# Maxima of two cross attentions added to the score banks by TensorE instead of subtracted by VectorE

## What was changed

Only attentions of kind "plain" (l1x and l3x) change. The maxima of a tile (128 x 16) are transposed by TensorE, negated by ScalarE on the way to SBUF (16 x 128), and added to the scores in their PSUM banks by two matmuls with an indicator of the heads (16 x 1,024). ScalarE's exp then reads PSUM. VectorE's subtraction is gone. Both halves of the next tile's scores are now issued ahead of the transposes.

```diff
--- before.py
+++ after.py
@@ -58,7 +58,7 @@
     "top": per_stage(l0a=2 * T, l1x=2 * T, l2x=T, l3a=2 * T, l3x=2 * T, l3g=T, l3h=T),
     "rden": per_stage(l0a=T, l1x=T, l2a=T, l2x=T, l3a=T, l3x=T, l3g=T, l3h=T),
     "less": per_stage(l0a=2 * T, l0x=T, l0f=1, l2x=T, l3a=2 * T, l3g=T, l3h=T),
-    "exp": per_stage(l0a=2 * T, l0f=1, l1x=2 * T, l2x=T, l3a=2 * T, l3x=2 * T, l3g=T, l3h=T),
+    "exp": per_stage(l0a=2 * T, l0f=1, l2x=T, l3a=2 * T, l3g=T, l3h=T),
     "b_out": per_stage(l0f=1, l1a=1, l2a=1, l2x=1, l3a=1, l3x=1),
 }
 
@@ -193,6 +193,7 @@
         plus_half = sb("plus_half", [P, 1])
         top = [sb(f"top{i}", [P, 16]) for i in range(2)]
         rden = [sb(f"rden{i}", [P, 16]) for i in range(2)]
+        less_top = [sb(f"less_top{i}", [16, P]) for i in range(2)]
 
         def halves(mem):
             return [mem[:, 0:512], mem[:, 512:1024]]
@@ -319,7 +320,7 @@
                 a["q_ready"](pe, t // 4)
             if g == 0:
                 pe.wait_ge(sem["keys_pool"], at(n, "keys_pool", t + 1))
-                fill(pe, f"{n}.s{t}", fulls=2, reads=a["parts"])
+                fill(pe, f"{n}.s{t}", fulls=4 if a["kind"] == "plain" else 2, reads=a["parts"])
             if g == 1 and a["kind"] != "topk":
                 pe.wait_ge(sem["keys_dve"], at(n, "keys_dve", t + 1))
             mem = memory(f"{n}.s{t}")
@@ -328,6 +329,30 @@
                                       a["q"][:, t * P + 64 * b:t * P + 64 * b + 64],
                                       keys[t % 2][:, 8 * g:8 * g + 8, 64 * b:64 * b + 64], start=True, stop=True)
             mm.then_inc(full(f"{n}.s{t}"), 1)
+
+        def top_T_tensor(pe, a, t):
+
+            n = a["n"]
+            pe.wait_ge(sem["top"], at(n, "top", 2 * t + 2))
+            mem = fill(pe, f"{n}.mT{t}", "B")
+            nc.tensor.transpose(mem[0:16, 0:P], top[t % 2][:, :], W("ident")).then_inc(full(f"{n}.mT{t}"), 1)
+
+        def top_T_scalar(act, a, t):
+
+            n = a["n"]
+            if t >= 2:
+                wait_full(act, f"{n}.s{t - 2}", 3)
+            mem = wait_full(act, f"{n}.mT{t}")
+            nc.scalar.mul(less_top[t % 2][:, :], mem[0:16, 0:P], -1.0).then_inc(read(f"{n}.mT{t}"), 1)
+
+        def fold_tensor(pe, a, t):
+
+            n = a["n"]
+            wait_read(pe, f"{n}.mT{t}")
+            mem = memory(f"{n}.s{t}")
+            for g in range(2):
+                nc.tensor.matmul(mem[:, 512 * g:512 * g + 512], less_top[t % 2][:, :], W("heads16")[:, 512 * g:512 * g + 512],
+                                 start=False, stop=True, skip_group_check=True).then_inc(full(f"{n}.s{t}"), 1)
 
         def transposes_tensor(pe, a, t, g):
 
@@ -385,10 +410,15 @@
             if "wv" in a:
                 values_tensor(pe, a["n"] + ".v", a["wv"], xnT)
             whole = a["parts"] == 1
+            plain = a["kind"] == "plain"
+            if plain:
+                top_T_tensor(pe, a, 0)
             for t in range(T + 3):
+                if plain and t < T:
+                    fold_tensor(pe, a, t)
                 if t + 1 < T:
                     scores_tensor(pe, a, t + 1, 0)
-                    if whole:
+                    if whole or plain:
                         scores_tensor(pe, a, t + 1, 1)
                 if a.get("wo") and t >= 3:
                     out_tensor(pe, a, t - 3)
@@ -396,12 +426,14 @@
                     outputs_tensor(pe, a, t - 1)
                 if t < T:
                     transposes_tensor(pe, a, t, 0)
-                if t + 1 < T and not whole:
+                if t + 1 < T and not whole and not plain:
                     scores_tensor(pe, a, t + 1, 1)
                 if t < T:
                     transposes_tensor(pe, a, t, 1)
                 if a.get("wo") and 2 <= t <= T + 1:
                     heads_T_tensor(pe, a, t - 2)
+                if plain and t + 1 < T:
+                    top_T_tensor(pe, a, t + 1)
                 lead(a["next"], "tensor", t - T, pe)
                 lead(a["n"], "tensor", ("step", t), pe)
 
@@ -415,7 +447,7 @@
             src = {}
             for g, cols, hs in parts:
                 mem = wait_full(dve, s, g)
-                if t >= 2:
+                if t >= 2 and kind != "plain":
                     wait_full(dve, f"{n}.t{t - 2}", g)
                 pr = prob[t % 2][:, cols]
                 src[g] = pr
@@ -427,17 +459,14 @@
                                                    in1=rel_bias[:, cols], op0=ALU.mult, op1=ALU.add).then_inc(read(s), 1)
                 else:
                     src[g] = mem[:, cols]
-            if t >= 2:
+            if t >= 2 and kind == "plain":
+                wait_full(dve, f"{n}.mT{t - 2}")
+            elif t >= 2:
                 a["less_done"](dve, t - 2, 1)
             for g, cols, hs in parts:
                 if kind != "plain":
                     wait_read(dve, s, g)
                 nc.vector.tensor_reduce(top[t % 2][:, hs], three(src[g]), AX, ALU.max).then_inc(sem["top"], 1)
-            if kind == "plain":
-                for g, cols, hs in parts:
-                    dve.wait_ge(sem["top"], at(n, "top", 2 * t + g + 1))
-                    tb = top[t % 2][:, hs].rearrange("p (h o) -> p h o", o=1).broadcast_to([P, 8, SEQ])
-                    nc.vector.tensor_tensor(three(prob[t % 2][:, cols]), three(src[g]), tb, ALU.subtract).then_inc(read(s), 1)
 
         def less_pool(pool, a, t):
 
@@ -515,10 +544,10 @@
             w = 1024 // a["parts"]
             cols = slice(w * g, w * g + w)
             a["less_done"](act, t, g)
-            if a["kind"] == "unit":
+            if a["kind"] in ("unit", "plain"):
                 if t >= 2:
                     wait_full(act, f"{n}.t{t - 2}", g)
-                mem = wait_full(act, f"{n}.s{t}", g)
+                mem = wait_full(act, f"{n}.s{t}", g + 2 if a["kind"] == "plain" else g)
                 nc.scalar.activation(prob[t % 2][:, cols], mem[:, cols], ACT.Exp, scale=a["scale"]).then_inc(read(f"{n}.s{t}"), 1)
             else:
                 nc.scalar.activation(prob[t % 2][:, cols], prob[t % 2][:, cols], ACT.Exp,
@@ -526,6 +555,8 @@
 
         def attention_scalar(act, a):
             n = a["n"]
+            if a["kind"] == "plain":
+                top_T_scalar(act, a, 0)
             for t in range(T + 3):
                 if a.get("copy") and t == 0:
                     a["copy"](act, a, 0)
@@ -552,6 +583,8 @@
                           .then_inc(read(f"{n}.ot{u}"), 1)
                     else:
                         nc.scalar.copy(attnT[u % 2][:, :], mem[:, 0:P]).then_inc(read(f"{n}.ot{u}"), 1)
+                if a["kind"] == "plain" and t + 1 < T:
+                    top_T_scalar(act, a, t + 1)
                 lead(a["next"], "scalar", t - T, act)
                 lead(a["n"], "scalar", ("step", t), act)
 
@@ -573,16 +606,14 @@
 
         def attention(n, kind, scale=1.0, heads=16, **more):
             a = dict(n=n, kind=kind, scale=scale, heads=heads, parts=2, next=STAGES[STAGES.index(n) + 1], **more)
-            if kind == "plain":
-                a["less_done"] = lambda eng, t, g: wait_read(eng, f"{n}.s{t}", g)
-            elif kind == "unit":
+            if kind in ("unit", "plain"):
                 a["less_done"] = lambda eng, t, g: None
             elif kind == "topk":
                 a["parts"] = 1
                 a["less_done"] = lambda eng, t, g: eng.wait_ge(sem["less"], at(n, "less", t + 1))
             else:
                 a["less_done"] = lambda eng, t, g: eng.wait_ge(sem["less"], at(n, "less", 2 * t + g + 1))
-            if kind == "unit":
+            if kind in ("unit", "plain"):
                 a["prob_ready"] = lambda eng, t, g: wait_read(eng, f"{n}.s{t}", g)
             else:
                 a["prob_ready"] = lambda eng, t, g: eng.wait_ge(sem["exp"], at(n, "exp", 2 * t + g + 1))
@@ -2386,6 +2417,7 @@
     put("c", "head_mask8", (feature[:, None] // 16 == np.arange(8)[None]).astype(np.float32))
     decay = np.exp(-0.01 * np.abs(pos[:, None] - pos[None]).astype(np.float32)) / np.float32(np.sqrt(128))
     put("c", "decay", np.tile(decay.astype(np.float32), (2, 1)))
+    put("c", "heads16", (np.arange(16)[:, None] == np.arange(1024)[None] // SEQ).astype(np.float32))
     put("c", "causal", np.tile(np.where(pos[None] <= pos[:, None], 0, MASKED).astype(np.float32), (2, 1)))
     for w in ("W_k", "W_v", "W_q", "W_down_kv", "W_up_k", "W_up_v", "W_o"):
         put("0a", "L0_attn_" + w, i["L0_attn_" + w])
```

## The computation

```python
def _L3_xattn_ref(query, key, value, Wq, bq, Wk, bk, Wv, bv, Wo, bo):
    NUM_HEADS = 16
    HEAD_DIM = D_MODEL // NUM_HEADS          # 8
    q = query @ Wq + bq
    k = key @ Wk + bk
    v = value @ Wv + bv
    ...
    scores = jnp.einsum('bhqd,bhkd->bhqk', q, k) / jnp.sqrt(jnp.asarray(HEAD_DIM, q.dtype))
    attn = jax.nn.softmax(scores, axis=-1)
    out = jnp.einsum('bhqk,bhkd->bhqd', attn, v)
    out = out.transpose(0, 2, 1, 3).reshape(B, S, D_MODEL)
    return out @ Wo + bo
```

## Baseline

| what | us |
|---|---|
| time, median of 3 runs (1125.85 to 1131.47) | 1129.35 |
| span of the profiled execution | 1133.2 |
| TensorE busy / VectorE busy / ScalarE busy / GpSimd busy in the span | 718.2 / 765.2 / 342.3 / 494.7 |
| l1x: first subtraction starts / last one | 335.1 / 367.9 |
| l1x, 338.20 to 360.60: TensorE and VectorE busy of 22.40 us; granted clock | 20.77 and 20.14; 1.00 |
| l3x: maxima of three successive tiles start at | 822.63, 827.39, 832.15 |
| l3x, 820.00 to 832.00: TensorE and VectorE busy of 12.00 us; granted clock | 12.00 and 9.04; 1.00 |
| VectorE's subtraction (L440), both halves of one tile | 1.28 |
| VectorE's spreading of two heads of keys (L312) | 0.40 |

### Its profile

One profiled execution on the slowest core, in us unless ns is written; L12 is line 12 of the kernel. 1 busy time (PEld: TensorE's weight loads), 2 busy tenths in 40 slices (PEclk: granted clock), 3 DMA queues, 4 the chain that ended last, 5 costly groups with the idle time before them and its releaser, 6 DMA issues.

```text
span 1133.2 us, 14761 instructions
## 1 busy us (share of the span) xinstructions
PE 718.2 (63%) x4950; PEld 411.0 (36%) x4950; DVE 765.2 (68%) x2766; ACT 342.3 (30%) x582; POOL 494.7 (44%) x353
## 2 busy tenths in 40 slices
PE   6874564784558745952234317778796668877785
PEld 3351231331325513531112214444453446434653
DVE  6756765347769579579999993576675665456643
ACT  2332122231215202431111114333352345234541
POOL 3653623003056017466454331465654981386411
PEclk9876876795769857995655556897896899888988
DMA  9000000000000030000000000000000000000000
GB/s 333 1 1 0 1 1 0 1 0 1 0 1 2 1 134 1 1 1 1 1 1 1 1 0 1 1 1 2 1 1 1 1 1 1 1 1 1 1 1 19
DMA packets 6442, 14.64 MB, mean 13 GB/s; under 512 B 224, under 2 KB 5472, under 8 KB 5600
## 3 DMA queue, kind: packets, MB, share of 16 engines
q1 hardware_dynamic: 6368, 13.71, 3.4%
HBM read 13.19 MB, written 0.52 MB: 12 GB/s over the span
## 4 chain that ended last, share of the span: by engine, by line
DVE 42%; PE 37%; issue 8%; ACT 7%; POOL 5%; DMA 0%; DVEq 0%; POOLq 0%; ACTq 0%
DVE scratch L1647 9%; PE psum L260 7%; DVE best L1640 6%; PE psum L327 5%; PE psum L341 3%; PE psum L353 3%; PE psum L2157 2%; DVE keys L312 2%; DVE prob L2056 2%; DVE top L435 2%; POOL rstd L230 2%; DVE xn L212 2%; DVE bn L205 1%; PE psum L1955 1%; PE psum L368 1%
## 5 line engine op out<-in xcount | busy, mean ns | idle before, releaser
L341 PE MATMUL psum<-w_c,prob 128*128 128x128 f32 x416 | 80.1, 330 | 144.9 <-POOL prob L1668 107.2
L228 POOL TENSOR_SCALAR var_eps<-mv 128x2 f32<-128x2 f32 x60 | 14.4, 239 | 289.1 <-DVE mv L207 289.0
L327 PE MATMUL psum<-keys,qT 128*64 128x512 f32 x384 | 121.5, 730 | 23.0 <-POOL keys L312 14.5
L341 PEld LDWEIGHTS psum<-w_c,prob 128*128 128x128 f32 x416 | 54.2, 165 | 190.1 <-POOL prob L1668 108.7
L524 ACT ACTIVATE prob<-prob 128x512 f32<-128x512 f32 (+1 forms) x72 | 48.2, 679 | 159.1 <-POOL prob L1665 73.3
L312 POOL TENSOR_TENSOR keys<-kcT,w_c 128x1792 f32<-128x1792 f32 (+1 forms) x24 | 79.8, 3326 | 22.2 <-PE psum L327 20.3
L543 ACT COPY probT<-psum 128x512 f32<-128x512 f32 x96 | 55.9, 585 | 107.8 <-PE psum L341 107.4
L1647 DVE MATCH_REPLACE8 scratch<-best,scratch 128x64 f32<-128x64 f32 x384 | 75.8, 256 | 0.0
L312 POOL TENSOR_TENSOR keys<-kT,w_c 128x1280 f32<-128x1280 f32 x24 | 59.3, 2477 | 32.6 <-ACT kT L243 12.2
L238 PE MATMUL psum<-w_c,xn 128*128 128x128 f32 x72 | 26.3, 450 | 70.6 <-DVE xn L212 69.8
L212 DVE TENSOR_SCALAR xn<-x_res,mv,rstd 128x128 f32<-128x128 f32 x96 | 46.6, 544 | 19.3 <-POOL rstd L230 19.3
(11 more groups left out here) (353 smaller groups left out, 1875.5 us busy)
## 6 DMA issues: line engine op xcount, KB each, us to landing
w_early<-in SPq DMA_DIRECT2D x1, 3698.0 KB, 12.5
w_early<-in_0f SPq DMA_DIRECT2D x1, 1745.0 KB, 12.1
w<-in SPq DMA_DIRECT2D x1, 1353.5 KB, 17.3
w_early<-in SPq DMA_DIRECT2D x1, 1220.0 KB, 14.5
w<-in SPq DMA_DIRECT2D x1, 1155.0 KB, 21.4
w_early<-in_0x SPq DMA_DIRECT2D x1, 1116.5 KB, 10.0
keys<-in_ctx SPq DMA_DIRECT2D x2, 512.0 KB, 7.9
x_res<-in_x SPq DMA_DIRECT2D x1, 512.0 KB, 4.2
```

The costliest lines, as they stand in the source:

```text
L327: mm = nc.tensor.matmul(mem[64 * b:64 * b + 64, 512 * g:512 * g + 512], a["q"][:, t * P + 64 * b:t * P + 64 * b + 64], keys[t % 2][:, 8 * ...
L341: mm = nc.tensor.transpose(mem[:, p * P:(p + 1) * P], prob[t % 2][:, p * P:(p + 1) * P], W("ident"))
```

## Expected

A loop through fold, scores, outputs, normalisation and maxima was taken to bound the cross attentions' steps: six rounds, 27 us, with the other terms 30 us each; the first load added 1.5 to 2: about +61 us, 1190 us, range 1172 to 1210.

## Measured

New time over old: 1.0769, so slower.

The changed kernel takes 1218.52 us (median of 4 runs, 1214.26 to 1221.24), the kernel before 1130.01 us (median of 4, 1125.85 to 1131.47). The ratio is 1.0769 with a 95% interval of 1.0735 to 1.0803: 88.5 us slower. The execution that was profiled is the fastest of the four (time 1214.26 us, span 1212.1 us).

A forecast was written before the change was run, and what follows sets the result against it.

The forecast's parts named there:

- What bounded a step before: First cross attention: a 4.47 us step, chained through VectorE's maxima, half the subtraction, ScalarE's exp, TensorE's transposes and scores.
- The loop: Both cross attentions: fold, scores, outputs, normalisation and maxima in a row, 8.9 us against 4.47 and about 9.3 against 4.76.
- The clock: TensorE: if its waits lower its granted clock, the cost is more than 61 us; no size given.
- The added work: Each step: two 512-column matmuls at least 1.71 us, a transpose about 0.3, a ScalarE pass about 0.45 with handovers.
- The step without outputs: In each cross attention, the step that has no outputs costs 1.5 us more.
- The longer first load: At the kernel's first load: the indicator adds 0.5 MB, 1.5 to 2 us at 333 GB/s.
- the outcome in which only the 0.61 us of subtraction would count: Cross attentions: maxima and fold overlap the previous tile's work, saving 8 us over sixteen steps, about 1121 us; faster: chance 0.03.

## Looking back

### Why the prediction missed

The forecast was 1190 us, 61 us more than before. The kernel took 1218.5 us, 88.5 more.

**What bounded a step before: right.** The prediction took 4.47 us for a step (one tile of 128 tokens) of the first cross attention, l1x. The trace has these 4.47 us, with a chain through maxima, subtraction, exp, transposes and half of the scores.

**The loop: right, and it is the main cause.** The prediction said that the next fold (the two matmuls that add the negated maxima to the scores) waits for maxima that VectorE takes only after normalising outputs which TensorE computes only after the fold before: 8.9 us a round against 4.47 in the first attention, 9.3 against 4.76 in the second, l3x. In the changed kernel the one round of l1x that ran wholly at full clock took 8.52 us. In l3x the rounds at full clock took 7.63 and 8.08 us there, and up to 8.95 with a fold over 128 rows, so the forecast was somewhat long. Taking the maxima before the normalisation, with all the added work left in, made the kernel 40 us faster (1196.7 to 1156.5 us, both with a fold over 128 rows). Between the first and the last maxima l1x got 19.9 us shorter (65.3 to 45.4) and l3x 13.5 (63.5 to 50.0). An estimate for l1x from rounds at full clock: 6 x (8.59 - 6.69) = 11.4 us are the shorter round, and most of the other 8.5 the clock that no longer fell.

**The clock: the step that failed.** The sum took every round at full speed and named a lower granted clock only as an "if", with nothing in the sum. TensorE was granted 1.00 in l1x before and 0.78 after (0.54 in the worst step, where fold, scores and outputs took 9.04 us instead of 4.77). The five rounds after the one of 8.52 us took 56.7 us; at 8.52 each they would have taken 42.6, and about 1 us of the difference is work of the next stage in the last of them. The two attentions grew by 44.3 and 41.5 us instead of 30 each. Two causes of the fall were shown. One is the fold's matmuls using 16 of 128 rows: padded with zeros to 128 rows, same columns and same order, the kernel took 1196.7 instead of 1218.5 us, and the step at 0.54 ran at 1.00. In what way the rows bear on the clock was not shown. The other is TensorE's wait for the maxima: with 128 rows the clock still fell to 0.83 in later steps of l1x, and with the wait cut from 2.1 + 0.4 to 0.8 us it stayed at 1.00 throughout l1x. Filling the wait with unused matmuls, with the fold left at 16 rows, made the kernel 13 us faster and left the clock of l1x at 0.83. The clock also fell without any fold: in the kernel before, with only both halves of the scores issued ahead of the transposes, TensorE waited 2.15 us once for VectorE's keys, the next step ran at 0.57, and l1x as a whole at 0.83 instead of 1.00. The Trainium skill (TensorE: Matmul & The Clock Gate, Part 1) says that the clock is set by how busy the array has recently been and has two levels, 1.2 and 2.4 GHz. The traces agree with the two levels, since the same four fold instructions took 1.98 us in one step and 3.77 in another.

**The added work: about right.** With the maxima first, the fold over 128 rows and the clock at 1.00 in nearly all steps, 25.6 us remain over the kernel before (1156.5 against 1130.9). They stand in the two attentions: from first to last maxima l1x took 45.4 against 32.1 us and l3x 50.0 against 36.1. A round of l1x took 6.69 against 4.47 us, with 1.98 for the fold, 0.27 for the transpose and a wait of 0.82 for ScalarE in it. The forecast had 1.71 for the fold at least; the timeline shows 1.98. The step without outputs had been put at 1.5 us more; it took 5.94 against 4.38 us.

**The longer first load: about right where it acts, gone later.** 1.5 to 2 us had been added for loading the indicator. TensorE's first matmul started at 8.17 us instead of 6.75, 1.4 us later (at 7.97 to 8.23 in the six kernels with the indicator, at 6.75 and 6.99 in the two without). But the first maxima of l1x came at 331.1 us, 2.9 us earlier than before, so the delay had been absorbed or outweighed by then; by which part was not looked into.

**A slip that changed nothing.** For the outcome in which only the 0.61 us of subtraction would count, the prediction wrote 8 us over sixteen steps; 16 x 0.61 is 9.8. It was given little weight and did not come.

Taken one after the other, the 88 us are: 22 for the 16 rows, 40 for the order of the maxima, 26 for what remains. That TensorE's added work makes up most of the 26 is argued from the rounds above and was not tested by itself. Another order of undoing them could share the clock's part out otherwise. Issuing both halves of the scores ahead of the transposes, alone on the kernel before, cost 7 us, about what l1x grew by from first to last maxima (32.1 to 39.8 us); that is part of the 26 or overlaps with it, which was not measured.

### What to carry to other kernels

Work moved from VectorE to TensorE is priced by the loop it closes: follow the new operand (here the maxima) around each engine's fixed order, and see what stands ahead of its producer. If a loop leaves TensorE waiting in every step, price a lower clock too, for the whole step and not only for the wait: rounds of 8.52 us at full clock took 10.2 to 13.0 here. A matmul with few contraction rows can cost clock for the instructions after it; with zero rows added the fold took the same 1.98 us, and the kernel got 22 us faster here.

### What the runs showed of the hardware

- Rows and clock: right behind a fold of 16 rows the scores took 3.52 us (granted clock 0.83 in the step) though TensorE was busy for 9.43 of 10.25 us; with the fold over 128 rows steps with longer waits, TensorE busy for 6.05 of 8.59 us, ran at 1.00, though later ones with the same waits had 0.83. The rows alone are worth 1218.5 against 1196.7 us.
- A VectorE addition with both inputs in SBUF took 0.29 us in the kernel before and 1.84, 1.86 and 2.48 us, in three experiments, when it began well before the end of GpSimd's spreading of keys; each time it ended just after GpSimd. The operation with a PSUM input just ahead of it, the scaling by the reciprocals of the sums, kept its 0.29 us. The Trainium skill (SBUF — State Buffer, SBUF: two separate sides) says that a VectorE operation with two SBUF inputs and a GpSimd operation that reads SBUF exclude each other for a whole instruction; these traces agree. Releasing the keys earlier in the changed kernel, which looks harmless, moved GpSimd onto that addition and cost 24 us (1242.3 against 1218.5 us).
